# A gated expert layer on one core: layernorm 1 taken apart, the gates summed token-major

## The chip, the cores and the metric

The kernel runs on one core of one Trainium2 chip. The metric is the device time of one execution in microseconds (us), here the median of three runs of the kernel before; lower is better. Engines are named as the profile names them: PE (TensorE matmul), PEld (its weight load), DVE (VectorE), ACT (ScalarE), POOL (GpSimd), SP (the engine whose queue issues most DMAs).

## What is computed

x has 1,024 tokens of 128 features. Every token chooses 64 (expert, weight) pairs among 8 experts; its gate for expert e is the sum of the weights of the choices that name e. All experts are computed for all tokens.

```python
def _L0_xattn_ref(x, weights, ensembles, proj_in, proj_out):
    h = jax.nn.relu(jnp.einsum('edi,bsi->bsed', proj_in, x))
    o = jnp.einsum('eid,bsed->bsei', proj_out, h)
    onehot = jax.nn.one_hot(ensembles, E, dtype=x.dtype)
    gate = jnp.einsum('bks,bkse->bse', weights, onehot)
    return jnp.einsum('bsei,bse->bsi', o, gate)
...
    gate = jnp.einsum('bsd,hd->bsh', x, wg)
    up = jnp.einsum('bsd,hd->bsh', x, wu)
    h = jax.nn.silu(gate) * up
    return jnp.einsum('bsh,dh->bsd', h, wd)
...
x = x + _L0_xattn_ref(_layernorm(x, axis=-1), ctx_512, itok_BxS2xS_0_7, L0_xattn_proj_in, L0_xattn_proj_out)
x = x + _L0_ffn_ref(_layernorm(x, axis=-1), L0_ffn_w_gate, L0_ffn_w_up, L0_ffn_w_down)
```

An expert has 256 hidden units, the second layer 384. Weights of the second layer are integers times 1/127.

## The kernel before

Activations lie feature-major: 128 features on the partitions, tokens along a row. The tokens are two halves of 512 (N), and a step n (0 to 15) is one half and one expert: steps 0 to 7 take half 0, steps 8 to 15 half 1. A step has two chunks of 128 hidden units; m = 2n + c counts them, 0 to 31, and is the index of the loop on PE, ACT and DVE. Every product is made as three matmuls of rounded parts: weight high (weh) by data high, weight low (wel) by data high, weight high by data low.

For one m: first_product(m) makes a hidden tile (hid, four banks, HR), hi_hidden(m) on ACT its relu rounded (hh), lo_hidden(m) on DVE the rest (hl), and second_product(m) adds the chunk into the step's output (outp, two banks). PE's list runs first_product(m), then second_product(m - 3), since LAG is 3. After both chunks apply_gate(n) on DVE multiplies the output by the gate of each token (gated), and accumulate(n) on POOL adds it to acc, which holds x.

The gate of a token must stand on all 128 partitions. The choices lie on the partitions (64, twice, high part of the weights on the first copy and low part on the second). mask(n) on DVE makes, over 128x512, weight where the id names the expert; gate(n) on PE multiplies it by a matrix of ones, so that the sum stands on every partition; gate_copy(n) on ACT moves it to SBUF (gbc). The mask of step 2 is made on POOL (mask_in_two).

Layernorm 1 is made token-major: tiles of 128 tokens come as xt, DVE takes bn_stats and bn_aggr, POOL the reciprocal root (reciprocal_root), DVE or ACT normalise, PE turns the tile (turn_norm), ACT and DVE split it (hi_norm, lo_norm) into nh and nl. Layernorm 2 goes the same way from acc, turned first (turn_y): half 0 in one group within the loop (turned at m = 22, statistics at 22 and 23, shift at 25, turned back at 30), half 1 in two groups of 256 tokens between the products of the second layer.

POOL's list holds the low parts of the expert weights (lo_expert), the accumulates, the roots, and the low parts of the second layer's weights (lo_ffn), three pieces, one ahead of each of the accumulates of steps 11, 12 and 13. Every engine runs its own list in order, and a wait holds all that stands behind it.

The second layer goes by quarters of 256 tokens: gate_up(k) makes gate and up for a chunk of 128 units, silu(k), multiply(k), hi_prod and lo_prod split the product, down(k) sums. All loads are issued by SP, the outputs too.

## Time and profile before

| | |
|---|---|
| Median of 3 runs | 82.33 us (81.38 to 82.83) |
| Span of the profiled execution | 79.5 us |
| PE busy | 72.4 us, 91% |
| DVE busy | 69.4 us, 87% |
| ACT busy | 50.9 us, 64% |
| POOL busy | 55.5 us, 70% |
| Loaded from HBM | 4.78 MB, over by about 16 us |
| Granted TensorE clock, mean | 0.995 |

The profile is one execution; its span runs from the first to the last instruction. The time of a run is larger than the span by what lies around it. A PE busy share counts overlapping matmuls.

### The profile page before, as it was taken

The page shows a single profiled execution, that of the slowest core. Times are in us where ns is not written, and L with a number is a line of the kernel's source. Part 1 is how long each engine was busy: PE and PEld are TensorE (multiplying, and loading weights), DVE is VectorE, ACT ScalarE, POOL GpSimd, SP SyncE. Part 2 cuts the span into 40 slices and gives each one's busy share as a digit, 9 for nine tenths or more (in the row PEclk, how much of TensorE's full clock was granted, in tenths as well). Part 3 has the DMA queues.
Part 4 walks back from the last instruction along what each step waited for, and adds up shares of the span by engine and source line. Part 5 has one row for each costly group of instructions (what it writes and reads, how often), then busy time and mean ns, then how long its engine had stood idle before and what let it go on. Part 6 is the DMA issues. An engine that isn't in the chain of part 4 may idle for free.

```text
span 79.5 us, 1247 instructions
## 1 busy us (share of the span) xinstructions
PE 72.4 (91%) x361; PEld 57.8 (73%) x361; DVE 69.4 (87%) x141; ACT 50.9 (64%) x108; POOL 55.5 (70%) x58
## 2 busy tenths in 40 slices
PE   3997979999999999999989999999959999999850
PEld 3743948888687886888768876688648996999720
DVE  0484999999999999999999999999999897587960
ACT  6119657988969658787935632998502649897400
POOL 6077998999999999506326049977976498476910
PEclk9999999999999999999999999999999999999997
DMA  0999999900000000000000000000000000000131
GB/s 18 219 260 378 345 404 395 356 32 0 0 0 8 4 0 4 0 0 0 0 0 0 0 0 0 8 4 0 0 0 0 0 0 0 0 0 8 66 132 66
DMA packets 3030, 5.38 MB, mean 68 GB/s; under 512 B 336, under 2 KB 1104, under 8 KB 3024
## 3 DMA queue, kind: packets, MB, share of 16 engines
q1 hardware_dynamic: 3024, 5.31, 19.7%
q8 instruction: 3, 0.05, 0.3%
q14 instruction: 3, 0.02, 0.1%
HBM read 4.78 MB, written 0.52 MB: 67 GB/s over the span
## 4 chain that ended last, share of the span: by engine, by line
DVE 47%; PE 28%; issue 7%; ACT 5%; DMA 5%; POOL 3%; SPq 1%; ACTq 0%; DVEq 0%; POOLq 0%
DVE msk L541 16%; DVE hl L548 15%; DVE gated L558 9%; PE hid L703 6%; PE hid L707 6%; PE hid L704 5%; DMA we<-w_experts 5%; PE outp L707 3%; PE outp L703 3%; PE outp L704 2%; DVE stats L497 2%; POOL acc L311 2%; ACT weh L366 2%; ACT gbc L401 2%; DVE fh L576 1%
## 5 line engine op out<-in xcount | busy, mean ns | idle before, releaser
L311 POOL TENSOR_TENSOR acc<-acc,gated 128x512 f32<-128x512 f32 (+1 forms) x16 | 21.3, 1331 | 8.9 <-DVE gated L558 8.8
L407 ACT ACTIVATE hh<-hid 128x512 fp32r<-128x512 f32 x32 | 19.1, 601 | 7.1 <-PE hid L707 6.4
L548 DVE SCALAR_TENSOR_TENSOR hl<-hid,hh 128x512 fp32r<-128x512 f32 x32 | 21.6, 677 | 0.0
L541 DVE SCALAR_TENSOR_TENSOR msk<-ids,chl 128x512 fp32r<-128x512 int32 x15 | 19.0, 1265 | 0.0
L703 PE MATMUL hid<-nh,weh 128*128 128x512 f32 (+1 forms) x34 | 13.3, 391 | 0.4 <-ACT nh L394 0.4
L703 PE MATMUL outp<-hh,weh 128*128 128x512 f32 (+1 forms) x32 | 12.7, 396 | 0.9 <-DVE gated L558 0.9
L707 PE MATMUL hid<-nl,weh 128*128 128x512 f32 (+1 forms) x34 | 13.1, 384 | 0.1
L704 PE MATMUL hid<-nh,wel 128*128 128x512 f32 (+1 forms) x34 | 12.8, 378 | 0.0
L401 ACT ACTIVATE gbc<-gate_ps 128x512 f32<-128x512 f32 x16 | 9.6, 600 | 4.5 <-PE gate_ps L699 4.4
L707 PE MATMUL outp<-hl,weh 128*128 128x512 f32 (+1 forms) x32 | 12.4, 387 | 0.1
L266 POOL TENSOR_TENSOR wel<-we,weh 128x512 fp32r<-128x512 f32 (+1 forms) x10 | 11.6, 1173 | 1.3 <-ACT weh L366 1.2
L704 PE MATMUL outp<-hh,wel 128*128 128x512 f32 (+1 forms) x32 | 12.3, 383 | 0.0
L558 DVE TENSOR_TENSOR gated<-outp,gbc 128x512 f32<-128x512 f32 (+1 forms) x16 | 10.6, 660 | 0.0
L298 POOL TENSOR_TENSOR rstd<-veps,neg_half 128x2 f32<-128x2 f32 (+1 forms) x6 | 4.9, 812 | 6.7 <-DVE veps L505 6.5
L703 PEld LDWEIGHTS outp<-hh,weh 128*128 128x128 f32 x32 | 6.0, 188 | 3.3 <-DVE gated L558 2.2
L366 ACT ACTIVATE weh<-we 128x512 fp32r<-128x512 f32 x8 | 5.0, 630 | 4.9 <-DMA we<-w_experts 4.7
L703 PEld LDWEIGHTS hid<-nh,weh 128*128 128x128 f32 x34 | 6.4, 188 | 2.2 <-POOL wel L266 1.1
L707 PEld LDWEIGHTS hid<-nl,weh 128*128 128x128 f32 x34 | 6.4, 188 | 1.9 <-DVE nl L521 0.6
L315 POOL TENSOR_TENSOR fl<-prod,fh 128x256 fp32r<-128x256 f32 x8 | 5.9, 737 | 2.6 <-ACT fh L418 2.5
L707 PEld LDWEIGHTS outp<-hl,weh 128*128 128x128 f32 x32 | 6.0, 188 | 1.6 <-DVE hl L548 0.3
L704 PEld LDWEIGHTS hid<-nh,wel 128*128 128x128 f32 x34 | 6.4, 188 | 1.0
L703 PE MATMUL hid<-nh,wfh 128*128 128x256 f32 x24 | 7.0, 292 | 0.1
(74 smaller groups left out, 140.0 us busy)
## 6 DMA issues: line engine op xcount, KB each, us to landing
we<-w_experts SPq DMA_DIRECT2D x8, 256.0 KB, 6.3
wf<-w_ffn SPq DMA_DIRECT2D x1, 576.0 KB, 8.1
cw<-ctx_kt SPq DMA_DIRECT2D x2, 256.0 KB, 5.8
ids<-ids_kt SPq DMA_DIRECT2D x2, 256.0 KB, 6.0
acc<-x_feat SPq DMA_DIRECT2D x1, 512.0 KB, 6.5
out_feat<-res SPq DMA_DIRECT2D x4, 128.0 KB, 1.7
xt<-x_tok SPq DMA_DIRECT2D x2, 128.0 KB, 2.5
xt<-x_tok SPq DMA_DIRECT2D x1, 256.0 KB, 5.0
```

The costliest lines, as they stand in the source:

```text
L266: nc.gpsimd.tensor_tensor(wel[:, e, c], we[:, e, c], weh[:, e, c].bitcast(f32), ALU.subtract).then_inc(w_lo, parts[1] - parts[0])
L311: nc.gpsimd.tensor_tensor(a, a, gated[:, n % 2, c], ALU.add).then_inc(acc_done, 1)
L315: nc.gpsimd.tensor_tensor(fl[:, k, :], prod[:, k % PR, :], fh[:, k, :].bitcast(f32), ALU.subtract).then_inc(fl_pool_ready, 1)
L366: nc.scalar.activation(weh[:, e, :], we[:, e, :], ACT.Copy).then_inc(w_hi, 1)
L401: nc.scalar.activation(gbc[:, n % 2, :], gate_ps[:, :], ACT.Copy).then_inc(gbc_ready, 1)
L407: nc.scalar.activation(hh[:, m % HR, :], hid[m % HR][:, :], ACT.Relu).then_inc(hh_ready, 1)
L541: nc.vector.scalar_tensor_tensor(out=msk[:, n % MR, :], in0=half(ids, h), scalar=float(n % E), in1=half(chl, h).bitcast(f32), op0=ALU.is_e ...
L548: nc.vector.scalar_tensor_tensor(out=hl[:, m % HR, :], in0=hid[m % HR][:, :], scalar=0.0, in1=hh[:, m % HR, :].bitcast(f32), op0=ALU.max, ...
L558: nc.vector.tensor_tensor(gated[:, n % 2, c], step_sum(n, c), gbc[:, n % 2, c], ALU.mult).then_inc(gated_ready, 1)
L703: nc.tensor.matmul(dst, wh, xh, start=start, stop=False)
L704: nc.tensor.matmul(dst, wl, xh, start=False, stop=False)
L707: return nc.tensor.matmul(dst, wh, xl, start=False, stop=stop)
```

## The change

Layernorm 1 is taken apart. For a positive factor r, relu(r z) = r relu(z), so 1/std of a token can be left out of the expert products and multiplied into its gates. x comes only feature-major, as acc. centre_x on PE multiplies it by the matrix I - 1/128, which takes the mean away; ACT and DVE split the result into nh and nl (hi_centred, lo_centred). ACT squares it (square), PE sums the squares over the features (sum_squares), which gives the variance of each token token-major, and DVE and POOL make 1/std of it (variance, reciprocal_root(0) and (1)). The second half is centred at m = 10.

The gates are made token-major. The choices' weights and ids (as floats, float_ids) stand one above the other in wk; PE turns them (turn_choices, half 0 behind the first products, half 1 at m = 9), ACT keeps them (keep_turned). For a batch of four experts DVE makes four masks of 128x256 (mask), one sum over 1,024 elements (sum_choices) and one product with 1/std (scale_gates). PE turns the 16 gate rows (turn_gates at m = 8, 14, 20, 24), ACT copies them (gate_rows), SP writes them to DRAM, waits, and issues four loads that broadcast one row of 512 gates each to all partitions (send_gates). apply_gate waits for its load. There are no gate products, no gate copies and no mask on POOL.

The bank of the gate product goes to the outputs: outp has four banks (OR), hid three (HR). So apply_gate runs later, in runs of one per m, at m = 10 to 13, 18 to 21, 24 to 27, 29 and 30. second_product of step n waits for the gate of step n - 4. Layernorm 2 of half 0 is turned at m = 26, its statistics are at 26 and 27, its shift at 28, the turn back after the loop. Expert 0's weights come in two parts, one issued by ACT, which also issues the choices of half 0; its high parts are made on DVE. The warm-up is 4 matmuls in place of 9. The products are in the order weh nh, weh nl, wel nh. fh and fl are rings of six.

The core of the diff:

```diff
-    HR = 4
+    HR = 3
+    OR = 4
     LAG = 3
-    WARM = 9
+    WARM = 4
...
+            def send_gates(b):
+                sp.wait_ge(rows_ready, b + 1)
+                sp.dma_start(gates_dram[b], rows[:, b, :]).then_inc(rows_out[b], 16)
+                sp.wait_ge(rows_out[b], 16)
+                for i in range(EB):
+                    n = b * EB + i
+                    src = gates_dram[b, i * TPH:(i + 1) * TPH, :].rearrange("t p -> (t p)")
+                    sp.dma_start(gbc[:, n, :], src.partition_broadcast(P)).then_inc(gbc_in[n], 16)
...
+            lo_expert(0)
+            lo_expert(1)
+            lo_expert(2)
             reciprocal_root(0)
-            reciprocal_root(1)
-            for e in range(3):
+            for e in range(3, 6):
                 lo_expert(e)
             for n in range(STEPS - 1):
+                accumulate(n, slice(0, N) if n < STEPS - 2 else slice(Q, N))
                 if n == 0:
-                    lo_expert(3)
-                    lo_expert(4)
-                    mask_in_two(MASK_BY_POOL)
+                    lo_expert(6)
+                if n == 1:
+                    lo_expert(7)
+                if n == 2:
+                    reciprocal_root(1)
+                if E + 1 <= n < E + 4:
+                    lo_ffn(n - E - 1)
+                if n == E + 3:
                     reciprocal_root(2)
...
+            act.dma_start(we[:, 0, 0:CH * P], w_experts[:, 0, 0:CH * P]).then_inc(we0_in[0], 16)
+            act.dma_start(half(ids, 0)[C:P, :], half(ids_kt, 0)[C:P, :]).then_inc(ids_in[0], 16)
+            act.dma_start(half(wk, 0)[0:C, :], half(ctx_kt, 0)[0:C, :]).then_inc(wk_in[0], 16)
+            act.wait_ge(zero_ready, 1)
+            nc.scalar.activation(table[:, :], zero[:, 0:1].bitcast(f32), ACT.Silu)
+            hi_centred(0)
+            hi_centred(1)
+            float_ids(0)
+            square(0)
+            square(1)
+            hi_expert(1)
             for m in range(M):
+                hi_hidden(m)
...
+                if m in (3, 5, 7, 9, 11):
+                    hi_expert(3 + (m - 3) // 2)
+                if m == 6:
+                    float_ids(1)
+                if m == 8:
+                    gate_rows(0)
+                if m == 9:
+                    keep_turned(1)
+                if m == 10:
+                    hi_centred(2)
+                if m == 11:
+                    square(2)
...
+            def mask(b, i):
+
+                h = b // 2
+                dve.wait_ge(wkt_ready, h + 1)
...
+                w = (tr_ps[:, :].rearrange("p (t c) -> p t c", t=TPH) if b == 0 else wkt[:, h, :, :])[:, :, 0:C]
+                out = msk[:, b % 2, i, :].rearrange("p (t c) -> p t c", t=TPH)
+                nc.vector.scalar_tensor_tensor(out=out, in0=wkt[:, h, :, C:P], scalar=float(b % 2 * EB + i),
+                                               in1=w, op0=ALU.is_equal, op1=ALU.mult).then_inc(mask_ready, 1)
+
+            def sum_choices(b):
+                dve.wait_ge(mask_ready, EB * (b + 1))
+                src = msk[:, b % 2, :, :].rearrange("p e (t c) -> p (e t) c", t=TPH)
+                nc.vector.tensor_reduce(gate[:, b, :], src, AX.X, ALU.add).then_inc(gate_ready, 1)
...
+            def centre_x(q):
+                pe.wait_ge(x_in[q], 16)
+                if q == 0:
+                    pe.wait_ge(centre_ready, 1)
+                if q == 2:
+                    pe.wait_ge(wkt_ready, HALVES)
...
+            def turn_gates(b):
+                pe.wait_ge(gates_ready, b + 1)
+                if b == 1:
+                    pe.wait_ge(veps_ready, HALVES)
+                if b > 1:
+                    pe.wait_ge(rows_ready, b)
...
+                    elif n >= OR:
+                        pe.wait_ge(gated_ready, n - OR + 1)
```

DVE in the middle of the loop, before: a step of two hl, one mask and one gate multiply.

```order
L558 TENSOR_TENSOR gated<-outp0,gbc 128x512
L548 SCALAR_TENSOR_TENSOR hl<-hid1,hh 128x512
L541 SCALAR_TENSOR_TENSOR msk<-ids,chl 128x512
L521 TENSOR_TENSOR nl<-tr_ps,nh 128x512
L548 SCALAR_TENSOR_TENSOR hl<-hid2,hh 128x512
L558 TENSOR_TENSOR gated<-outp1,gbc 128x512
```

DVE now, from m = 16 (hid1) to m = 19 (the second hid1): the sum of batch 2 and the first gate multiply of the second run, both at m = 18.

```order
L565 SCALAR_TENSOR_TENSOR hl<-hid1,hh 128x512
L516 SCALAR_TENSOR_TENSOR msk<-wkt 128x256
L565 SCALAR_TENSOR_TENSOR hl<-hid2,hh 128x512
L516 SCALAR_TENSOR_TENSOR msk<-wkt 128x256
L565 SCALAR_TENSOR_TENSOR hl<-hid0,hh 128x512
L522 TENSOR_REDUCE gate<-msk 128x16
L531 TENSOR_TENSOR gates<-gate,rstd 128x16
L574 TENSOR_TENSOR gated<-outp0,gbc 128x512
L565 SCALAR_TENSOR_TENSOR hl<-hid1,hh 128x512
L574 TENSOR_TENSOR gated<-outp1,gbc 128x512
L516 SCALAR_TENSOR_TENSOR msk<-wkt 128x256
```

The gate multiply stood behind one hl; now a sum and a scaling stand in front of it where a run begins.

POOL in the second half, before: the root of layernorm 2 (rstd 128x4) ahead of the low parts of the second layer's weights (wfl).

```order
L311 TENSOR_TENSOR acc<-acc,gated 128x512 x4
L298 TENSOR_TENSOR rstd<-veps,neg_half 128x4
L311 TENSOR_TENSOR acc<-acc,gated 128x512 x2
L292 TENSOR_TENSOR wfl<-wff,wfh 128x384
L311 TENSOR_TENSOR acc<-acc,gated 128x512
L292 TENSOR_TENSOR wfl<-wff,wfh 128x384
L311 TENSOR_TENSOR acc<-acc,gated 128x512
L292 TENSOR_TENSOR wfl<-wff,wfh 128x384
```

POOL now; the seven accumulates are steps 3 to 9.

```order
L280 TENSOR_TENSOR rstd<-veps,neg_half 128x4
L288 TENSOR_TENSOR acc<-acc,gated 128x512 x7
L269 TENSOR_TENSOR wfl<-wff,wfh 128x384
L288 TENSOR_TENSOR acc<-acc,gated 128x512
L269 TENSOR_TENSOR wfl<-wff,wfh 128x384
L288 TENSOR_TENSOR acc<-acc,gated 128x512
L269 TENSOR_TENSOR wfl<-wff,wfh 128x384
L280 TENSOR_TENSOR rstd<-veps,neg_half 128x4
L288 TENSOR_TENSOR acc<-acc,gated 128x512 x2
```

The root now stands behind all three wfl.

PE at m = 23 and 24 now: the turn of the last gate batch between the second product of m = 20 (n = 10, outp2) and the first product of m = 24 (hid0).

```order
L790 MATMUL hid2<-nh,wel 128x512
L751 MATMUL outp2<-hh,weh 128x512
L752 MATMUL outp2<-hh,wel 128x512
L755 MATMUL outp2<-hl,weh 128x512
L728 MATMUL tr_ps<-ident,gates 128x128
L786 MATMUL hid0<-nh,weh 128x512
```

All products behind this row wait for it.

## Rows read from the trace of the kernel before

**Rows 1.** The page, part 1: busy us, share of the span, instructions.
```profile
PE 72.4 (91%) x361; PEld 57.8 (73%) x361; DVE 69.4 (87%) x141; ACT 50.9 (64%) x108; POOL 55.5 (70%) x58
```

**Rows 2.** Windows: stretch, busy PE, PEld, DVE, ACT, POOL, granted clock, DMA share, GB/s.
```profile
18.89:44.78 25.89, 25.41 (x113) 19.94 (x112) 25.89 (x39) 19.37 (x38) 17.86 (x13) 1.00 0.00 1
```

**Rows 3.** Timeline of ACT: start us, us, instruction, idle before and its releaser.
```profile
18.89 0.60 ACT L407 ACTIVATE hh<-hid 128x512 fp32r<-128x512 f32 x1
...
44.78 0.60 ACT L407 ACTIVATE hh<-hid 128x512 fp32r<-128x512 f32 x1
...
49.16 0.46 ACT L388 ACTIVATE xn<-tr_ps,shift,rstd 128x128 f32<-128x128 f32 x1 [2.43 <-DVE shift L511]
49.52 0.59 ACT L401 ACTIVATE gbc<-gate_ps 128x512 f32<-128x512 f32 x1
50.00 0.60 ACT L407 ACTIVATE hh<-hid 128x512 fp32r<-128x512 f32 x1
```

**Rows 4.** Timeline of PE in the second half of the loop.
```profile
43.67 0.39 PE L699 MATMUL gate_ps<-msk,ones 128*128 128x512 f32 x1
...
45.26 0.39 PE L703 MATMUL hid<-nh,weh 128*128 128x512 f32 x1
...
53.48 0.60 PE L668 MATMUL tr_ps<-ident,xn 128*128 128x128 f32 x4
53.83 0.48 PE L703 MATMUL hid<-nh,weh 128*128 128x512 f32 x1
```

**Rows 5.** Timeline of DVE: a mask beside POOL, and one without.
```profile
33.00 1.49 DVE L541 SCALAR_TENSOR_TENSOR msk<-ids,chl 128x512 fp32r<-128x512 int32 x1
...
47.18 0.68 DVE L541 SCALAR_TENSOR_TENSOR msk<-ids,chl 128x512 fp32r<-128x512 int32 x1
47.78 0.68 DVE L548 SCALAR_TENSOR_TENSOR hl<-hid,hh 128x512 fp32r<-128x512 f32 x1
```

**Rows 6.** Timeline of POOL: accumulate, root, low part of second-layer weights.
```profile
32.65 1.29 POOL L311 TENSOR_TENSOR acc<-acc,gated 128x512 f32<-128x512 f32 x1 [0.82 <-DVE gated L558]
...
46.75 1.02 POOL L298 TENSOR_TENSOR rstd<-veps,neg_half 128x4 f32<-128x4 f32 x1 [3.25 <-DVE veps L505]
...
50.45 1.47 POOL L292 TENSOR_TENSOR wfl<-wff,wfh 128x384 fp32r<-128x384 f32 x1
```

**Rows 7.** Timeline of PE: the first product of the second layer.
```profile
60.80 0.28 PE L703 MATMUL hid<-nh,wfh 128*128 128x256 f32 x1
```

**Rows 8.** Timeline of the head, all engines.
```profile
0.71 1.28 ACT L428 ACT_TABLE_LOAD   x1 [0.71 <-PEq L888]
...
1.29 4.21 PE L655 MATMUL outp<-zero 128*128 128x512 f32 x9 [1.29 <-POOL zero L324]
...
2.57 0.43 SPq L228 DMA_DIRECT2D cw<-ctx_kt  x1
2.98 0.49 DVE L497 BATCH_NORM_STATS2 stats<-xt 128x6 f32<-128x128 f32 x2 [2.98 <-DMA xt<-x_tok]
...
7.39 0.35 PE L703 MATMUL hid<-nh,weh 128*128 128x256 f32 x1 [0.40 <-ACT nh L394]
```

**Rows 9.** Timeline of DVE: the shift, and two operations of 256 elements.
```profile
48.98 0.15 DVE L511 SCALAR_TENSOR_TENSOR shift<-mv,rstd 128x4 f32<-128x4 f32 x1
...
60.51 0.43 DVE L564 TENSOR_TENSOR acc<-acc,gated 128x256 f32<-128x256 f32 x1
60.85 0.42 DVE L558 TENSOR_TENSOR gated<-outp,gbc 128x256 f32<-128x256 f32 x1
```

**Rows 10.** DMA issues: queue, instruction, count, KB each, median us to landing.
```profile
we<-w_experts SPq DMA_DIRECT2D x8, 256.0 KB, 6.3
...
out_feat<-res SPq DMA_DIRECT2D x4, 128.0 KB, 1.7
xt<-x_tok SPq DMA_DIRECT2D x2, 128.0 KB, 2.5
```

**Rows 11.** Windows, one stretch behind PE's last matmul; columns as in rows 2.
```profile
78.00:79.00 1.00, 0.00 (x0) 0.00 (x0) 0.00 (x0) 0.00 (x0) 0.00 (x0) 0.85 0.39 131
```

More of the change, by code:

```diff
@@ L110, in xattn_ffn_program @@
         wfl = sb("wfl", [P, 3 * FC * P], f32r)
-        chl = sb("chl", [P, T], f32r)
-        named = sb("named", [P, N])
-        msk = sb("msk", [P, MR, N], f32r)
-        gbc = sb("gbc", [P, 2, N])
+        wkt = sb("wkt", [P, HALVES, TPH, P])
+        msk = sb("msk", [P, 2, EB, TPH * C])
+        gate = sb("gate", [P, BATCHES, GB])
+        gates = sb("gates", [P, BATCHES, P])
+        rows = sb("rows", [GB, BATCHES, P])
+        gbc = sb("gbc", [P, STEPS, N])
         gated = sb("gated", [P, 2, N])
-        hh = sb("hh", [P, HR, N], f32r)
@@ new lines, in centre_x, with turn_choices @@
+            def centre_x(q):
[4 more added lines that the diff above has]
+                    pe.wait_ge(wkt_ready, HALVES)
+                dst, src = ((outp[2 + q][:, 0:Q], quarter(acc, q)) if q < 2 else (tr_ps[:, :], half(acc, 1)))
+                nc.tensor.matmul(dst, centre[:, :], src, start=True, stop=True).then_inc(centred, 1)
+            def turn_choices(h):
+                pe.wait_ge(ids_float, h + 1)
+                pe.wait_ge(wk_in[h], 16)
+                if h == 0:
+                    pe.wait_ge(ident_ready, 2)
+                else:
+                    pe.wait_ge(rows_ready, 1)
+                for t in range(TPH):
+                    c = h * N + t * P
+                    last = nc.tensor.transpose(tr_ps[:, t * P:(t + 1) * P], wk[:, c:c + P], ident[:, :])
+                last.then_inc(wk_turned, 1)
@@ new lines, in sum_squares @@
+            def sum_squares(h):
+                pe.wait_ge(squared, (2, 3)[h])
+                for t in range(TPH):
+                    c = h * N + t * P
+                    last = nc.tensor.matmul((outp[1], tr_ps)[h][:, 2 * t:2 * t + 2], sq[:, c:c + P], mean_col[:, :],
+                                            start=True, stop=True)
+                last.then_inc(var_done, 1)
+            def turn_gates(b):
[4 more added lines that the diff above has]
+                    pe.wait_ge(rows_ready, b)
+                nc.tensor.transpose(tr_ps[:, 0:P], gates[:, b, :], ident[:, :]).then_inc(gates_turned, 1)
@@ new lines, in turn_y @@
+            def turn_y(g):
+                if g == 0:
+                    pe.wait_ge(rows_ready, BATCHES)
+                    pe.wait_ge(acc_done, E)
+                elif g == 1:
+                    pe.wait_ge(nl_ready, BEHIND + 1)
+                    pe.wait_ge(acc_last, CH)
+                else:
+                    pe.wait_ge(gated_ready, STEPS + 1)
+                    pe.wait_ge(acc_done, STEPS)
+                for i in GROUPS[g]:
+                    last = nc.tensor.transpose(turned_tile(g, i), acc[:, i * P:(i + 1) * P], ident[:, :])
+                last.then_inc(y_turned, 1)
@@ L715, in first_products_by_quarters @@
                         w = slice(m * P, (m + 1) * P)
-                        by_hi(quarter(hid[m], q), weh[:, 0, w], wel[:, 0, w], quarter(nh, q))
+                        dst = quarter(hid[m], q)
+                        nc.tensor.matmul(dst, weh[:, 0, w], quarter(nh, q), start=True, stop=False)
                         if m == 0:
                             pe.wait_ge(nl_ready, q + 1)
-                        last = by_lo(quarter(hid[m], q), weh[:, 0, w], quarter(nl, q))
+                        nc.tensor.matmul(dst, weh[:, 0, w], quarter(nl, q), start=False, stop=False)
+                        if m == 0 and q == 0:
+                            pe.wait_ge(w_lo, 1)
+                        last = nc.tensor.matmul(dst, wel[:, 0, w], quarter(nh, q), start=False, stop=True)
                         if q == 1:
@@ L732, in first_product @@
                 w = slice(c * P, (c + 1) * P)
-                by_hi(hid[m % HR][:, :], weh[:, e, w], wel[:, e, w], half(nh, h))
-                if c == 0 and e == 0:
-                    pe.wait_ge(nl_ready, BEHIND)
-                by_lo(hid[m % HR][:, :], weh[:, e, w], half(nl, h)).then_inc(hid_done, 1)
+                dst = hid[m % HR][:, :]
+                nc.tensor.matmul(dst, weh[:, e, w], half(nh, h), start=True, stop=False)
+                nc.tensor.matmul(dst, weh[:, e, w], half(nl, h), start=False, stop=False)
+                if c == 0 and h == 0:
+                    pe.wait_ge(w_lo, 2 * e + 1)
+                nc.tensor.matmul(dst, wel[:, e, w], half(nh, h), start=False, stop=True).then_inc(hid_done, 1)
             def second_product(m):
@@ L826, in _ @@
                     second_product(m - LAG)
-                if m % CH and m > CH and m < M:
-                    gate(m // CH - 1)
+            turn_norm(0)
             last_products_by_quarters()
@@ L832, in _ @@
             gate_up(1)
-            turn_y(4)
+            turn_y(1)
             gate_up(2)
-            turn_y(5)
+            turn_y(2)
             gate_up(3)
```

569 lines of the change are left out of this document (281 added, 288 removed).

## The prediction

> **What bounds the kernel now.** I read the page first. PE is busy 72.4 us of 79.5, DVE 69.4 [rows 1]; PE's matmul times overlap, so 91% does not say that PE sets the pace. The windows, cut at two points of the expert loop, show DVE busy for the whole of the 25.89 us between 18.89 and 44.78, and PE for 25.41 [rows 2]. These borders are ACT instructions: the ninth hh (m = 8) starts at 18.89 and the one of m = 24 at 44.78 [rows 3]; 16 passes of the loop take 25.89 us, 1.62 each. The timelines say why. PE starts one 128x512 matmul every 0.228 us (43.67 to 45.26 is seven starts, 1.59) [rows 4], so the six products of a pass need 1.37 and the gate product of every second pass 0.23: 1.48. DVE does per two passes two hl (0.60 apart), one gate multiply (0.60) and one mask. A mask takes 0.68 when it runs alone (47.18) but 1.49 where POOL's accumulate of 1.29 began before it (33.00 beside 32.65), both operands in SBUF [rows 5, 6]; so 3.2 us for two passes. DVE is the bound in the loop, by 0.14 a pass over PE. After the loop the first gate_up product starts at 60.80; from there to the end are 18.7 us [rows 7].
>
> **The change, part by part.** Times are from the profiled execution, span 79.5; the median of the runs shown is 82.33, 2.83 more, and I carry the difference over. I write T(m) for the start of first_product(m) on PE. Its tile stands 0.46 (two more starts) + 0.39 (one matmul, [rows 4]) = 0.85 later; ACT makes hh in 0.60 and DVE hl in 0.60, when both are free. PE by itself makes a pass in 1.37.
>
> *The head.* The layernorm chain before the first product (7.39) goes, the first x quarter is there at 2.98 as now, and the warm-up is 4 matmuls, not 9 in 4.21 us [rows 8]. But ACT's list becomes the head: three DMA issues (0.43 each) from 0.71, the table load 1.28 and its use 0.20 until 3.5, then two nh (0.4 each for half the size of a 0.60 copy, the second after its quarter and a slow centre product, by 5.2), the ids cast 0.6, two squares 0.4 each, weh 1 at 0.6: 7.2. Then hh(0), the wkt copy and hh(1) at the 0.48 at which ACT's instructions follow each other (49.52 to 50.00) and weh 2: 9.3. POOL's wel 2 (1.3, an operation of the accumulate's size) is there at 10.7, and first_product(4) needs it for its third matmul: T(4) = 10.2. Four passes and turn_gates(0) later T(8) = 15.9 and hh(8) starts at 16.7, 2.2 ahead of now [rows 3, 8]. Here I choose by ACT's chain; PE alone would be 1 us earlier, and DMA landings later than now 1 us later.
>
> *What leaves and comes on PE.* The 16 gate products leave with PE's own waits for them. Between m = 8 and 24 come four transposes (0.35 to 0.44: x4 at 53.48, the next product at 53.83), the centre product of 512 columns, four sums of squares (two columns each, 0.3), three gate transposes (0.11 each). For the centre product no row exists: an f32r product of its size takes 0.23 [rows 4], the nearest f32 operation, a transpose, 0.11 per 128 columns, 0.44. I take 0.44. Sum 1.5. The Trainium skill, "FP8 and Floating Point Precision", section TensorE Precision Notes, says true FP32 makes four passes; an estimate from it is 0.9, and the sum would be 0.5 more.
>
> *What comes on DVE.* Sixteen masks of 256 elements (0.34 each, the step from 60.51 to 60.85 of an operation of that size; up to 1.2 beside POOL), four reductions of 1,024 elements, four scalings (0.15, as the shift). The reduction has no row: 0.60 is 512 elements and 0.34 is 256 [rows 5, 9], so 0.26 per 256: 1.12; were it to handle two elements a step, 0.6. With 32 hl and 14 gates DVE has some 40 us of work in the loop, where it now has no room at all between 18.89 and 44.78 [rows 2]; it is no longer full. That hides the masks. It does not hide the order in which things are handed over, and there are seven places where PE waits for something that DVE or ACT can only begin after the tile of the pass just before:
> - m = 9: turn_choices(1) waits for the gate rows 0, behind hh(8) on ACT: 0.85 + 0.60 + 0.35 = 1.8 after T(8), PE is there at 1.37: **0.4**.
> - m = 10: centre_x(2) waits for the wkt copy, behind hh(9) and weh: 0.85 + 0.60 + 0.60 + 0.60 = 2.65 against 1.37: **1.3**.
> - m = 11: second_product(8), fifth step, reuses bank 0 and waits for gated 0; behind T(10) lie 0.85, hh 0.60, nh 0.60, nl 0.60, gate 0.60 = 3.25; PE is there after three products, 2.05: **1.2**.
> - m = 12: wel 6 is on POOL behind accumulate(0): 1.27 + 1.27 (1.29 is the accumulate's row, less where they follow each other) after gated 0, PE's third matmul wants it 1.15 after it: **1.4** [rows 6].
> - m = 14: turn_gates(1) waits for variance(1): 0.85 + 0.60 + hl 0.60 + gate 0.60 + 0.15 = 2.8 against 1.37: **1.45**.
> - m = 19: second_product(16) waits for gated 4, which DVE does at m = 18 behind hl, reduction and scaling: 0.85 + 0.60 + 0.60 + 1.12 + 0.15 + 0.60 = 3.9 against 2.05: **1.9**.
> - m = 24: turn_gates(3) waits for the gates summed at m = 23: 0.85 + 0.60 + 0.60 + 1.12 + 0.15 = 3.3 against 1.37: **2.0**.
>
> Together 9.65. So m = 8 to 24 takes 16 x 1.37 + 1.5 + 9.65 = 33.1 against 25.9: **+7.2**.
>
> *From m = 24 to the first gate_up.* gated 8 ends at T(24) + 2.65. DVE now applies gates at m = 24, 25, 26 and 27, and POOL must do accumulate 8 to 11 (1.27 each) with three lo_ffn (1.45) between them, and only then the reciprocal root (1.02): 5.1 + 4.35 + 1.0 = 10.45, that is T(24) + 13.1 [rows 6]. The statistics are there long before: gate 11 and they follow hl(27), so T(24) + 4.5 + 2.05 + 0.60 + 1.0 = 8.2, and root could be done at 9.2. shift_of(0) stands on DVE at m = 28, in front of hl(29), gate 12 and hl(30), and ACT's normalise in front of hh(29); both stop for it. That is the wait that costs ACT 2.43 us now (xn at 49.16 behind the shift at 48.98) [rows 3, 9]. PE has drained at about T(24) + 11.4. Then four xn and three hh follow each other: 4 x 0.36 + 3 x 0.48 after T(24) + 13.25 gives 16.1, turn_norm(0) 0.44, the twelve last products 1.44: gate_up(0) at T(24) + 18.1, 17.25 after hh(24), against 60.80 - 44.78 = 16.0 now: **+1.2**.
>
> *The tail* is the same work in other banks. But gate 14, the two halves of gate 15 and acc follow on nl, and turn_y(1) waits for them: 0.60 + 0.34 x 4 = 2.0 after gate_up(0), PE is there after 1.44: **+0.6**.
>
> *DRAM round trip.* Each batch writes 8 KB and reads four broadcasts of 256 KB. Bounds: 1.7 (a store) + 0.43 + 2.5 (a 128 KB load) = 4.6, and 1.7 + 0.43 + 6.3 (a 256 KB load in a full queue) = 8.4 [rows 10]. The queue is empty by then: I take 4.6 to 5. Batch 0 has 5.7 us from its rows to gate 0, batch 1 has 7.0, the others more. So nothing; at 8.4 it would be 2.7 + 1.4.
>
> **Sum:** -2.2 + 7.2 + 1.2 + 0.6 = +6.8; span 86.3, time 82.33 + 6.8 = 89.1.
>
> **Rivals.**
> 1. *PE sets the pace (faster).* The bet of the shorter PE list: 1.37 a pass, start 2 us earlier. If none of the hand-overs cost anything, 9.65 and the end's 4.15 (18.1 less 8 x 1.37 + 0.44 + 0.68 + 0.44 + 1.44) go: 75.3. For it: DVE's sum is smaller and the output ring is four banks. Against: PE runs through the list in order, and 0.85 + 0.60 are rows, not choices. It decides where over half of the 13.8 us of waits is hidden; less than 5.4 left and the time is faster by 2%.
> 2. *Waits partly hidden (same).* Half hidden: 82.2.
> 3. *PE's clock falls (slower still).* The hole of 3 us at T(24) + 11.4 and the next before turn_norm are longer than any stall now. Now the granted clock is 1.00 (2.4 GHz) as long as PE works and 0.85 between 78 and 79, when PE does nothing any more [rows 11]. In the head nine warm-up matmuls took 0.47 each, twice 0.228 [rows 8]. If 4 us of products go at that pace after the hole, +2: 91.1. "TensorE: Matmul & The Clock Gate", section What's actually happening, of the Trainium skill states the rule: activity releases the clock, idleness brings it back. By it this rival would come true; the rows show the fall only after PE's work is over.
> 4. *The round trip is long:* 8.4 us, +4: 93.2.
>
> **How the numbers follow.** Forecast 0.57, rival 3 0.18, rival 4 0.07, rival 1 0.10, rival 2 0.08. A measurement here tells about 2%, 80.7 to 84.0, from no change. Faster 0.10, same 0.08, slower 0.82. The forecast's own bounds: head 1 either way, reductions 0.5 less each at two places, centre 0.5 more, mask collisions 0.7 more, the end 1: 86 to 91.5. With rivals 3 and 4 the range goes up to 93.0; down to 85.0 for waits that overlap more than I let them. Left out are rivals 1 and 2.
>
> **What would show it.** Right: hh(8) at 16 to 17.5; hh(8) to hh(24) about 33 us; PE idle before turn_gates(3), before second_product(16) and second_product(8) with DVE named, before centre_x(2) with ACT; POOL busy without a gap from gated 8 to the root; ACT's xn idle over 4 us behind the shift. Wrong: a pass near 1.4 to 1.5 throughout, DVE's reduction near 0.6, gated waiting for DMA of gbc, a granted clock under 1.0 after the hole, or a first product later than 5.

## The result, and the profile after

| | before | after |
|---|---|---|
| median of the runs | 82.13 us (81.38 to 82.83) | 95.5 us (94.45 to 96.13) |
| span of the profiled execution | 79.5 us | 93.4 us |
| mean granted clock in it | 1.00 | 0.936 |
| hh(8) to hh(24) | 25.89 us [rows 2, 3] | 38.05 us |
| hh(24) to the first gate_up | 16.0 us [rows 3, 7] | 18.66 us |

The median before is here that of four runs; ahead of the prediction three were on record, with 82.33. The changed kernel is slower by a factor of 1.166, interval 1.159 to 1.173. The forecast was 89.1 with 85 to 93: the direction is right, the size is outside the range. Some executions of most of these kernels take 2 to 6 us longer at a lower mean clock (in the traces of experiments 1 and 4 the granted clock falls once more, between 28 and 43 us); the ratios leave them out, so where a median holds such runs I go by the ratio and the lower runs, and a gain counted from 95.5 may be up to 0.4 us smaller than it says, as the three lower runs of the changed kernel average 95.15.

The page of the kernel after, parts 1, 2 and 5 (columns as in [rows 1]; in part 2 a digit is a tenth of a fortieth of the span, in part 5 a group's busy time and mean, then the idle time ahead of it and what ended it):

```profile
PE 76.4 (82%) x366; PEld 60.8 (65%) x366; DVE 60.5 (65%) x126; ACT 43.9 (47%) x97; POOL 47.9 (51%) x57
...
PE   4899999985755849982999279999936999999960
...
PEclk9999999999999999999589966999997599999996
...
L288 POOL TENSOR_TENSOR acc<-acc,gated 128x512 f32<-128x512 f32 (+1 forms) x16 | 20.0, 1252 | 29.0 <-DVE gated L574 28.7
L565 DVE SCALAR_TENSOR_TENSOR hl<-hid,hh 128x512 fp32r<-128x512 f32 x32 | 21.9, 685 | 17.6 <-ACT hh L402 17.5
L402 ACT ACTIVATE hh<-hid 128x512 fp32r<-128x512 f32 x32 | 19.1, 600 | 29.2 <-PE hid L790 29.1
```

DVE has 8.9 us less work than in [rows 1], and every engine is idle more. ACT waits for PE, DVE for ACT, POOL for DVE: the work goes round in a chain and no engine is full. PE's digits show the holes, and PEclk three dips, each behind a hole. The windows, columns as in [rows 2]:

```profile
17.98:56.03 38.05, 28.48 (x114) 21.08 (x113) 25.11 (x43) 14.99 (x31) 15.07 (x12) 0.93 0.25 84
...
44.00:48.00 4.00, 4.00 (x12) 3.05 (x12) 2.00 (x4) 0.74 (x2) 2.51 (x2) 0.57 0.01 2
52.00:56.00 4.00, 1.76 (x5) 1.48 (x6) 2.15 (x4) 0.00 (x0) 0.00 (x0) 0.78 0.42 145
56.00:60.00 4.00, 4.00 (x17) 3.21 (x17) 2.42 (x4) 1.35 (x3) 1.29 (x1) 0.79 0.18 44
68.00:72.00 4.00, 1.99 (x8) 1.25 (x8) 2.97 (x6) 2.97 (x7) 1.30 (x2) 0.91 0.00 0
72.00:76.00 4.00, 4.00 (x25) 4.00 (x24) 2.98 (x7) 0.98 (x2) 2.68 (x3) 0.66 0.00 0
```

In the loop PE works 28.5 of 38.05 us, where it worked 25.41 of 25.89 [rows 2]. Which instructions it stood at is in its timeline (start, duration, instruction, idle before and releaser); these are the rows with a wait between hh(8) and the first gate_up:

```profile
18.86 0.63 PE L711 MATMUL tr_ps<-ident,wk 128*128 128x128 f32 x4 [0.23 <-ACT rows L383]
21.96 1.10 PE L700 MATMUL tr_ps<-acc,centre 128*128 128x512 f32 x2 [1.09 <-ACT wkt L379]
26.41 0.47 PE L751 MATMUL outp<-hh,weh 128*128 128x512 f32 x1 [1.29 <-issue]
28.96 0.50 PE L790 MATMUL hid<-nh,wel 128*128 128x512 f32 x1 [1.16 <-POOL wel L262]
33.91 0.30 PE L728 MATMUL tr_ps<-ident,gates 128*128 128x128 f32 x1 [1.47 <-DVE veps L505]
43.80 0.64 PE L751 MATMUL outp<-hh,weh 128*128 128x512 f32 x1 [2.01 <-DVE gated L574]
54.23 0.47 PE L728 MATMUL tr_ps<-ident,gates 128*128 128x128 f32 x1 [2.32 <-DVE gates L531]
69.21 0.50 PE L751 MATMUL outp<-hh,weh 128*128 128x512 f32 x1 [1.67 <-ACT hh L402]
71.24 1.09 PE L747 MATMUL tr_ps<-ident,xn 128*128 128x128 f32 x4 [0.80 <-ACT xn L389]
```

The first seven are the seven places of the prediction, m = 9, 10, 11, 12, 14, 19 and 24, with the releasers that it named (at 26.41 the row says "issue"; gated 0 ended at 26.31). Counted as the working counts, from the start of the last product plus its 0.228 to the next start, they are 0.4, 1.25, 1.46, 1.32, 1.64, 2.17 and 2.47 us: 10.7 against 9.65.

### The profile page after: what moved, and what is told of

Its sections match the earlier page's. It is cut to its first block, busy times and chain, and to the rows that moved or that the text cites. A ratio compares the mean times of both kernels' runs of the same rounds, so it can differ in the third digit from the quotient of the medians.

```text
span 93.4 us, 1240 instructions
## 1 busy us (share of the span) xinstructions
PE 76.4 (82%) x366; PEld 60.8 (65%) x366; DVE 60.5 (65%) x126; ACT 43.9 (47%) x97; POOL 47.9 (51%) x57
## 4 chain that ended last, share of the span: by engine, by line
PE 45%; issue 15%; POOL 12%; ACT 11%; DVE 9%; DMA 4%; SPq 0%; POOLq 0%; ACTq 0%; DVEq 0%
PE outp L751 7%; PE outp L755 7%; PE outp L752 6%; ACT hh L402 5%; POOL acc L288 5%; PE hid L790 5%; POOL wel L262 4%; PE hid L786 4%; DMA acc<-x_feat 4%; PE hid L787 4%; DVE gated L574 3%; DVE gate L522 3%; PE hid L751 3%; PE hid L755 2%; PE hid L752 2%
## 5 line engine op out<-in xcount | busy, mean ns | idle before, releaser
L751 PE MATMUL outp<-hh,weh 128*128 128x512 f32 (+1 forms) x34 | 14.5, 425 | 5.0 <-DVE gated L574 2.0
L752 PE MATMUL outp<-hh,wel 128*128 128x512 f32 (+1 forms) x34 | 14.0, 413 | 0.0
L786 PE MATMUL hid<-nh,weh 128*128 128x512 f32 x30 | 13.7, 458 | 0.0
L790 PE MATMUL hid<-nh,wel 128*128 128x512 f32 x30 | 12.4, 414 | 1.3 <-POOL wel L262 1.2
L787 PE MATMUL hid<-nl,weh 128*128 128x512 f32 x30 | 12.3, 409 | 0.0
L752 PEld LDWEIGHTS outp<-hh,wel 128*128 128x128 f32 x34 | 7.3, 214 | 1.2
L516 DVE SCALAR_TENSOR_TENSOR msk<-wkt 128x256 f32<-128x256 f32 x12 | 7.1, 592 | 0.0
L280 POOL TENSOR_TENSOR rstd<-veps,neg_half 128x4 f32<-128x4 f32 (+1 forms) x5 | 4.5, 893 | 2.2 <-DVE veps L547 1.1
L389 ACT ACTIVATE xn<-tr_ps,shift,rstd 128x128 f32<-128x128 f32 x6 | 2.7, 466 | 5.6 <-DVE shift L553 5.6
L751 PE MATMUL hid<-nh,wfh 128*128 128x256 f32 x18 | 5.3, 292 | 0.0
```

What stands on the lines that cost most here:

```text
L516: nc.vector.scalar_tensor_tensor(out=out, in0=wkt[:, h, :, C:P], scalar=float(b % 2 * EB + i), in1=w, op0=ALU.is_equal, op1=ALU.mult).then ...
L751: nc.tensor.matmul(dst, wh, xh, start=start, stop=False)
L752: nc.tensor.matmul(dst, wl, xh, start=False, stop=False)
L786: nc.tensor.matmul(dst, weh[:, e, w], half(nh, h), start=True, stop=False)
L787: nc.tensor.matmul(dst, weh[:, e, w], half(nl, h), start=False, stop=False)
L790: nc.tensor.matmul(dst, wel[:, e, w], half(nh, h), start=False, stop=True).then_inc(hid_done, 1)
```

## The experiments

Eleven kernels. "Changed" is the kernel after the change; all compute what it does: experiments 1 and 10 only add products with zeros, experiment 9 repeats a write. A stretch is named by its ends: hh(m) is the start of ACT's hh of pass m, gate_up the first product of the second layer.

### 1. Keep TensorE busy in the holes

```diff
+            def keep_busy(count, bank, semaphore, value):
+                pe.wait_ge(semaphore, value)
+                for _ in range(count):
+                    nc.tensor.matmul(bank[:, :], zero[:, 0:P], zero[:, :], start=True, stop=True)
...
                 if m == 24:
+                    keep_busy(9, tr_ps, rows_ready, 3)
```

and likewise 8 of them at m = 19, 7 ahead of second_product(29) and 4 ahead of turn_norm(0).

> The changed kernel with 28 matmuls of zeros more, put where PE sat still for 2 us: 8 before second_product(16), 9 before turn_gates(3), 7 before second_product(29), 4 before turn_norm(0), into banks that nothing reads then. All waits stay. Theory A (the holes of over 2 us let TensorE's clock fall to 1.2 GHz, and the products behind them run at 0.43 in place of 0.23 us): the granted clock stays at 1.00 in 44 to 48, 54 to 58 and 71 to 75, the starts behind the holes are 0.23 apart, and the kernel is 3.5 to 4.7 us faster than the changed one (95.5), 91 to 92. Theory B (only the waits count, products at half speed are hidden by the next wait anyway): under 1 us faster, 94.5 to 95.5.

Ratio 1.115, interval 1.103 to 1.128, that is 91.1 us: 4.0 less than the 95.15 of the changed kernel's lower runs. The windows of its trace, columns as in [rows 2]:

```profile
32.00:36.00 4.00, 3.11 (x8) 2.03 (x8) 1.36 (x3) 1.01 (x2) 1.00 (x2) 0.50 0.00 0
...
44.00:48.00 4.00, 3.83 (x18) 2.82 (x17) 3.88 (x7) 1.48 (x4) 1.12 (x1) 1.00 0.01 5
...
52.00:56.00 4.00, 3.60 (x17) 2.64 (x16) 3.71 (x7) 0.60 (x1) 1.34 (x1) 1.00 0.73 249
...
72.00:76.00 4.00, 3.35 (x28) 3.12 (x27) 3.35 (x9) 1.55 (x4) 3.11 (x3) 1.00 0.00 0
```

The clock is 1.00 at all three places. From hh(19) to the first gate_up this takes 28.45 us, in the changed kernel 32.87: 4.4 us, and the holes are still there, only filled. So up to the first gate_up the lower clock costs 4.4 us in the changed kernel; of these the stretch behind gate_up gives back 0.8 (it takes 19.5 us here and 18.7 there). In the profiled execution the clock fell at 28 to 38 us instead, where no filler stood.

### 2. lo_ffn earlier on GpSimd

```diff
-                if E + 1 <= n < E + 4:
-                    lo_ffn(n - E - 1)
+                if 4 <= n < 7:
+                    lo_ffn(n - 4)
```

> The changed kernel with the three lo_ffn on POOL behind accumulate 4, 5 and 6 in place of 9, 10 and 11. Theory A (POOL's list ahead of the root of layernorm 2 holds shift_of(0), and with it hh(29) and the last products): root and shift come about 1.8 us earlier (68.0 to 66.2), the hole of PE before second_product(29) all but closes, and if the clock then stays up the last products take 1.4 in place of 2.6: 3.0 to 3.6 us faster than 95.5, about 92. Without the clock's share 1.8 to 2.1. Theory B (PE would wait there for something else, or it is given back in the tail): under 0.7 us.

92.0 us in the two lower runs, 3.4 less. The root on POOL and ACT's xn come without lo_ffn in front of them:

```profile
64.43 1.02 POOL L280 TENSOR_TENSOR rstd<-veps,neg_half 128x4 f32<-128x4 f32 x1
...
65.68 0.46 ACT L389 ACTIVATE xn<-tr_ps,shift,rstd 128x128 f32<-128x128 f32 x1 [3.15 <-DVE shift L553]
```

xn follows hh(28) by 3.7 us, not 5.4, and hh(24) to gate_up falls from 18.66 to 15.93. More went than the backlog: the hole ahead of second_product(29) is gone, and the granted clock is 1.00 from 68 to 76 us, where it was 0.91 and 0.66. Two things more stand in its windows and PE's timeline:

```profile
44.00:48.00 4.00, 4.00 (x19) 3.25 (x19) 3.23 (x7) 1.34 (x3) 4.00 (x4) 1.00 0.02 4
...
53.33 0.33 PE L728 MATMUL tr_ps<-ident,gates 128*128 128x128 f32 x1 [3.06 <-DVE gates L531]
```

The first dip of the clock is missing behind an unchanged hole of 2.18 us at m = 19, where the edit cannot have done it, since the first lo_ffn comes only behind that hole; and the wait ahead of turn_gates(3) is 3.22 us where it was 2.47. So the 3.4 us are not the price of this edit alone.

### 3. Gate ahead of the sum

```diff
+                if 18 <= m < 22:
+                    apply_gate(m - 14)
                 if m == 18:
                     sum_choices(2)
                     scale_gates(2)
-                if 18 <= m < 22:
-                    apply_gate(m - 14)
```

with turn_gates(2) and (3) and their copies one pass later (m = 21 and 25).

> The changed kernel with apply_gate(4) ahead of the sum of batch 2 within m = 18, turn_gates(2) and its copy at m = 21 in place of 20, turn_gates(3) and its copy at 25 in place of 24. Theory A (each hand-over costs what stands between tile and hand-over; a hole under about 1.5 us leaves the clock up): 1.4 us less wait at m = 19, 1.37 less at the turn of batch 3, and the products behind both at full speed, 1.5 and 1.6 more: 5.5 to 6 us faster than 95.5, about 89.7. Theory B (hand-overs only): 2.7 to 2.8 faster, about 92.7. Theory C (the waits only move to the gate loads from DRAM, as batch 3's rows leave one pass later): under 1 us faster, and gated waits for the load of gbc.

Ratio 1.088, interval 1.079 to 1.097: 88.9 us, 6.6 less. PE's timeline at the two places and ahead of second_product(29):

```profile
42.30 0.50 PE L751 MATMUL outp<-hh,weh 128*128 128x512 f32 x1 [0.65 <-DVE gated L574]
...
51.74 0.33 PE L728 MATMUL tr_ps<-ident,gates 128*128 128x128 f32 x1 [1.51 <-DVE gates L531]
...
63.77 0.50 PE L751 MATMUL outp<-hh,weh 128*128 128x512 f32 x1 [0.82 <-ACT hh L402]
```

The waits go from 2.17 and 2.47 to 0.81 and 1.67 and the clock is 1.00 in every window up to 88 us. The hole ahead of second_product(29) shrinks too, from 1.82 to 0.97, and the third dip stays out. From hh(8) to gate_up this takes 50.0 us for 56.7. Of the 6.7 us the two waits are 2.2 and the third 0.85; what is left, 3.7, is the clock, less a new wait of 0.33. The stretch behind gate_up gives back 0.9.

### 4. Both of these

The edits of 2 and 3 in one kernel.

> The edits of the last two together. If their gains lie on one path and do not overlap, the sum: 8.5 to 9.6 us faster than 95.5, 86 to 87. If the second only moves what the first removes: about 89.

The gains do not add up: 89.3 us in the two lower runs, no better than experiment 3. Each of 2 and 3 had counted the third dip of the clock as its own; with experiment 3 it is gone already, and what lo_ffn adds is 1.3 us of backlog (hh(28) to gate_up 8.8 for 10.1 us), less 0.6 that it costs ahead of turn_gates(3) (2.26 for 1.67): lo_ffn keeps POOL busy beside DVE's masks of batch 3, and the four take 2.75 us, the longest 1.29, where they took 2.15 in experiment 3. These figures are from stretches of its trace in which the clock is 1.00. The missing 1.1 us beyond that may lie in the clock, 0.98 in the two lower runs and 1.00 in those of 3; no trace of them exists, so this stays open.

### 5. Only the early places

PE: turn_gates(0) at m = 6, turn_choices(1) at 8, turn_gates(1) at 13, sum_squares(1) at 15. DVE: gating of 0 to 3 one pass earlier and ahead of lo_centred(2), variance(1) at 15. ACT's copies move with the turns. POOL, where wel 6 had stood behind the accumulate:

```diff
             for n in range(STEPS - 1):
-                accumulate(n, slice(0, N) if n < STEPS - 2 else slice(Q, N))
                 if n == 0:
                     lo_expert(6)
-                if n == 1:
+                accumulate(n, slice(0, N) if n < STEPS - 2 else slice(Q, N))
+                if n == 0:
                     lo_expert(7)
-                if n == 2:
+                if n == 3:
                     reciprocal_root(1)
```

> Only the steps between m=6 and m=15 are moved as in the full rearrangement, the rest stays as in the changed kernel. Theory A: the five waits at m=9 to m=14 (0.4, 1.25, 1.46, 1.32, 1.64: 6.1 us) go, the two of 2.2 and 2.5 us at m=19 and m=24 stay with the falls of the clock behind them; time 95.5 - 6 = 89 to 90, and no execution shows the clock falling between 28 and 40 us. Theory B (VectorE would be the next to be late, so most of the early waits only move to m=19): 93 to 95.

Ratio 1.066, interval 1.058 to 1.074: 87.3 us, 8.2 less, more than expected. hh(8) to hh(14) takes 9.64 us, where it took 17.02; PE's own pace would be 8.2. The waits at m = 19 and 24 are as they were (2.17 and 2.61), but only the second has a dip of the clock behind it, as the windows show:

```profile
36.00:40.00 4.00, 1.99 (x9) 1.46 (x9) 3.86 (x7) 1.01 (x2) 1.60 (x2) 1.00 0.01 2
...
48.00:52.00 4.00, 4.00 (x14) 3.04 (x13) 1.90 (x4) 1.34 (x3) 1.28 (x1) 0.57 0.13 31
```

The third dip is missing too (the hole ahead of second_product(29) is 1.00 us). So the 8.2 us are the five waits and two dips less, and the first of the two had the same hole in front of it. One of its four runs took 90.4 at a clock of 0.935, so that the clock never falls elsewhere was too much to say.

### 6. The whole order redone

The edits of 5 and of 2, and: turn_gates(3) at m = 25, DVE's gating of 4 to 7 at m = 17 to 20 with gate 4 ahead of the sum, masks at 13 to 16 and 18 to 21, sum(2) at 17, sum(3) at 22, shift_of(0) at 29, normalise in pairs at m = 30 and 31.

> The changed kernel with every step of the new chain moved to where its input is ready: on TensorE the turn of the x rows, the choices, the centre product, the turns of batches 1 and 2 and the squares' sum each one or two passes later or behind work that lets them be served; on VectorE the sum over the eight gates is put behind the gating of the passes that wait for it; lo_ffn of three choices on GpSimd ahead of the root. Nothing is computed differently. Theory A (the whole excess is order: a PE that stands in a queue behind a turn or a product whose input is late, and the clock that falls behind such waits): the waits of 0.4, 1.25, 1.46, 1.32, 1.64, 2.2 and 2.5 us go, 10.8 in all, with the 4.5 us of lower clock; PE then runs at its pace of 1.37 us a pass, first gate_up product at 56 to 58 us (74.7 in the changed kernel), span 75 to 77, time 77 to 79, under the 82.2 of the kernel before. Theory B (VectorE's and ScalarE's added work does not fit between the passes, wherever it is put; the waits come back at other places): gate_up at 63 or later, time 84 to 88.

80.5 us; ratio to the kernel before 0.9865, interval 0.982 to 0.991. Fifteen of the changed kernel's 95.5 us were order. hh(8) to hh(24) takes 25.17 us and gate_up comes at 59.00, 1.8 ahead of [rows 7]. It missed the 77 to 79 that were expected, and the windows and the timelines of POOL, DVE and PE say where:

```profile
40.00:44.00 4.00, 3.73 (x17) 2.78 (x16) 4.00 (x7) 1.40 (x3) 4.00 (x4) 1.00 0.74 223
44.00:48.00 4.00, 3.03 (x15) 1.95 (x15) 3.96 (x7) 1.14 (x3) 1.27 (x2) 1.00 0.11 41
...
40.58 1.29 POOL L288 TENSOR_TENSOR acc<-acc,gated 128x512 f32<-128x512 f32 x1
...
40.86 1.29 DVE L516 SCALAR_TENSOR_TENSOR msk<-wkt 128x256 f32<-128x256 f32 x1
...
45.29 0.33 PE L732 MATMUL tr_ps<-ident,gates 128*128 128x128 f32 x1 [0.83 <-DVE gates L531]
```

DVE is full there: hl, a gating, a mask in each pass, and a mask beside POOL takes 1.29 us where it takes 0.41 alone. The sum then comes late and PE stands 1.0 us at 44.3. A wait of 0.8 more stands at 61.4, in the tail.

### 7. Refined once, and again

Masks and sums of batches 2 and 3 one or two passes earlier, turn_gates(2) at m = 19, the gating of 12 at 28, and gate 14 ahead of lo_norm(0):

> The rearranged kernel (80.5) with three more moves, nothing computed differently: the masks and the sum of batch 2 and 3 one or two passes earlier into VectorE's idle time at 26 to 34 us (0.67, 0.54, 0.30, 0.34), so that the sum of batch 3 no longer stands at 43.82 in the stretch where VectorE is full; the gating of choice 12 one pass earlier; the gating of choice 14 ahead of the low half of the norm (VectorE idle 0.97 there). Theory A (what is left over the best hand-made estimate are those waits: 0.42, 1.0, 0.31 us at 42 to 47 and 0.8 at 61.4): 1.5 to 2 us faster than the rearranged kernel, 78.5 to 79.2. Theory B (VectorE is full there whatever the order, and the waits come back elsewhere): within 0.5 of 80.5.

79.9 us, ratio 0.972: 0.65 better than experiment 6, not 1.5. The waits at 44.3 and 61.4 are gone, but one of 0.82 came at m = 19 and one of 1.71 at the end, where the shift, at m = 29 since experiment 6, now stood behind one gating more:

```profile
57.48 0.66 PE L755 MATMUL tr_ps<-ident,xn 128*128 128x128 f32 x4 [1.71 <-ACT xn L389]
```

So the shift goes in front of hl(29):

```diff
-                if m == 29:
+                if m == 28:
                     shift_of(0)
```

> The refined kernel (79.9) with one VectorE instruction moved, the shift of the first norm one low half earlier (rstd is there at 53.86, the shift stood behind hl until 54.48 and ended at 55.41), nothing computed differently. Theory A (the 1.71 us for which TensorE waits for xn at 57.5 hangs on that place in VectorE's queue): xn starts at about 54.2 instead of 55.44, the wait falls to about 0.5, time 78.7 to 79.0. Theory B (ScalarE's queue or the root on GpSimd decides): 79.5 or more.

78.84 us; ratio 0.9688, interval 0.9625 to 0.9751: 3.1% faster than the kernel before. In its trace (windows, PE's timeline):

```profile
17.96:43.19 25.23, 24.40 (x109) 19.19 (x108) 23.49 (x41) 14.84 (x29) 17.82 (x15) 1.00 0.39 123
...
55.42 0.66 PE L755 MATMUL tr_ps<-ident,xn 128*128 128x128 f32 x4 [0.38 <-ACT xn L389]
```

The wait fell as expected, to 0.38, and hh(8) to gate_up from 40.70 to 39.39 us. The gain over the kernel before is in hh(24) to gate_up (14.16 for 16.0 us), in the head (0.9 in this execution, 0.2 in that of the kernel refined once, whose head is the same), and in the loop it is 25.23 for 25.89.

### 8. One hole, made on purpose

Experiment 6 with turn_gates(3) and its copy one pass earlier, at m = 24.

> The rearranged kernel, in which the granted clock is 1.00 from 0 to 76 us, with the turn of batch 3 on TensorE (and its copy on ScalarE) one pass earlier, so that TensorE stands there for its sum: the wait of 1.0 us becomes one of about 2.3, all else as it was. Theory A (a wait of 2.2 to 2.5 us is enough by itself for the clock to fall behind it): a stretch of 3 us with the granted clock at 0.5 to 0.6 behind the hole, and the first gate_up product 2.5 to 3 us later than its 59.00 (1.3 for the wait, 1.5 for the clock); time 82.5 to 83.5. Theory B (in the changed kernel it was the waits before it that counted, or the fall costs little): clock 1.00, at most 1.3 us later, 80.5 to 81.9.

83.05 us, 2.5 more. PE's timeline and the windows:

```profile
41.74 0.39 PE L759 MATMUL outp<-hl,weh 128*128 128x512 f32 x1
44.87 0.33 PE L732 MATMUL tr_ps<-ident,gates 128*128 128x128 f32 x1 [2.74 <-DVE gates L531]
...
45.51 0.40 PE L794 MATMUL hid<-nh,wel 128*128 128x512 f32 x1
...
46.49 0.63 PE L759 MATMUL outp<-hl,weh 128*128 128x512 f32 x1
...
45.00:46.00 1.00, 1.00 (x5) 0.81 (x6) 0.42 (x1) 0.06 (x1) 0.00 (x0) 0.93 0.00 0
46.00:47.00 1.00, 1.00 (x4) 0.74 (x3) 0.43 (x1) 0.68 (x2) 0.00 (x0) 0.50 0.00 0
```

hh(8) to hh(24) takes 27.71 for 25.17 us, and gate_up comes 43.0 us behind hh(8) for 40.4. The hole was expected at 2.3 us and is 2.9. One hole of this size, in a kernel whose clock was 1.00 until 76 us without it, brings the granted clock to 0.50, the 1.2 GHz level, from about 46.0 to 49.3; products then start 0.43 apart instead of 0.228. Theory A holds.

### 9. The gates written twice

```diff
                 sp.wait_ge(rows_out[b], 16)
+                sp.dma_start(gates_dram[b], rows[:, b, :]).then_inc(rows_out[b], 16)
+                sp.wait_ge(rows_out[b], 32)
```

> The changed kernel with the write of each gate row to DRAM made twice, one after the other, before the broadcast is loaded: the trip gets longer by one landed write, about 1.7 us. Theory A (the trip is not on the path; gating waits for VectorE's own queue and PE for the turns): within 0.5 us of the changed kernel, no wait of gated on the broadcast above 0.5 us. Theory B (the trip is what gating waits for, the rival of a long DRAM round trip): four batches later by 1.7 us each, of which at least the first and the last show, +2 to +6 us.

96.1 us, 0.6 more than the changed kernel where at most 0.5 was expected, and 57.2 for 56.7 us from hh(8) to gate_up, though with the dips of the clock at other places (one from 32 to 39 us, none behind m = 19), so that this says little by itself. For batch 0, in the timelines of SP's queue and DVE:

```profile
19.19 0.34 SPq L224 DMA_DIRECT2D gates_dram<-rows  x1
20.56 0.31 SPq L226 DMA_DIRECT2D gates_dram<-rows  x1
21.92 1.76 SPq L231 DMA_DIRECT2D gbc<-gates_dram  x4
...
26.09 0.68 DVE L576 TENSOR_TENSOR gated<-outp,gbc 128x512 f32<-128x512 f32 x1
```

Each write adds 1.36 us and the gating at 26.09 still follows its neighbour without a wait. In the whole trace no instruction of DVE waits for a load of gbc. The trip is off the path; the 0.6 is within what single runs of the changed kernel differ by.

### 10. Nine warm-up products

WARM = 9 instead of 4 in the changed kernel.

> The changed kernel with the nine warm-up products of the kernel before in place of its smaller number. Theory A (the head is set by the x load and the table load, not by PE): first product within 0.3 us of 5.4, time within 1 us of the changed kernel. Theory B (fewer warm-up products left PE at the lower clock for a stretch at the start, which costs): 1 to 2 us faster.

95.05 us, the same within the spread. But the first product comes at 6.94 us, where it came at 5.38: it was expected within 0.3 of 5.4, so PE's warm-up does hold the head when it is nine long. The profiled execution shows another thing: its loop begins 1.2 us later (hh(8) at 19.22), but the clock stays at 1.00 from 44 to 48 and from 72 to 76, with holes of 2.17 and of 1.64 plus 1.06 us in front (2.17 and 1.82 plus 1.07 in the changed kernel):

```profile
44.00:48.00 4.00, 2.92 (x13) 2.39 (x14) 3.19 (x7) 0.85 (x3) 2.65 (x2) 1.00 0.01 2
72.00:76.00 4.00, 3.33 (x28) 3.16 (x27) 3.41 (x9) 1.39 (x4) 2.75 (x3) 1.00 0.00 0
```

hh(8) to gate_up takes 53.7 instead of 56.7 us. So two dips are worth some 3 us, in line with experiment 1, and a hole of 2.2 us brings a dip in one execution and none in another.

## Why the prediction was wrong

**The head: direction right, size off.** Forecast -2.2, measured -0.9 (hh(8) at 17.98). ACT's list was the right chain; its steps were about 1 us too short. The second x quarter landed at 4.7, weh 2 was done at 10.34 and not 9.3, wel 2 at 11.79 and not 10.7, and first_product(4), begun at 11.12, waited for it at its third matmul, as the working had it. In the traces of experiments 1 to 4 and 9, with the same head, hh(8) lies between 17.3 and 18.4, so one execution places it only to half a microsecond.

**m = 8 to 24: right in its places, too small.** Forecast 33.1 us, measured 38.05. All seven waits came, in order and with their releasers. Their sum was 10.7, not 9.65; the longest two, m = 19 and 24, were each 0.3 to 0.5 too small, where the reduction takes 1.20 for the 1.12 taken and the rest is spread over the five steps in front of them. The centre product takes 0.94 us, not the 0.44 chosen (from 21.96 to the second product behind it, at 23.13, less one start of 0.228). It is two instructions in the trace, and the other sum, with the 0.9 estimated from the Trainium skill's page "FP8 and Floating Point Precision", section TensorE Precision Notes (true FP32 makes four passes), is borne out. The squares' sums took 0.81 us for eight products of two columns, not 0.3. Together these make 2.1 of the 5.0 us missing. The clock makes 2.2: hh(19) to hh(24) takes 14.21 us, and 12.04 in experiment 1. The last 0.7 is not placed in full; some of it is that PE's first start behind a hole takes 0.30 to 0.34 and not 0.228 (26.41 to 26.71, 28.96 to 29.30).

**The step that failed: rival 3, its price and its place.** The working let the clock fall only behind holes "longer than any stall now", after the loop, at +2 us and with a chance of 0.18, and kept it out of the forecast. It fell behind three holes, two of them inside the loop, of 2.17, 2.47 and 1.82 us plus 1.07; experiment 1 prices the three at 4.4 us up to gate_up, experiment 8 shows that one hole, of 2.9 us, is enough, and in experiment 3 waits of 0.81 and 1.67 at the same places leave it at 1.00. With 4.4 the forecast would have stood at 93.5. The Trainium skill, "TensorE: Matmul & The Clock Gate", section What's actually happening, states that activity releases the clock and idleness brings it back; by it the rival should have been part of the forecast, since the waits of 1.9 and 2.0 us that the working had found were idleness of the same kind, and longer than any stall of the kernel before, whose longest in the loop and up to gate_up is 1.06 us (PE at 58.66, counted in the same way). That the execution profiled had all three dips is in part chance: behind the hole at m = 19 four other traces show none (the last section).

**m = 24 to gate_up: mechanism right.** Forecast 17.25, measured 18.66. POOL's queue was the chain, as its timeline and those of DVE and ACT show:

```profile
58.09 1.29 POOL L288 TENSOR_TENSOR acc<-acc,gated 128x512 f32<-128x512 f32 x1 [6.13 <-DVE gated L574]
...
66.00 1.01 POOL L269 TENSOR_TENSOR wfl<-wff,wfh 128x384 fp32r<-128x384 f32 x1
66.97 1.01 POOL L280 TENSOR_TENSOR rstd<-veps,neg_half 128x4 f32<-128x4 f32 x1
...
68.02 0.16 DVE L553 SCALAR_TENSOR_TENSOR shift<-mv,rstd 128x4 f32<-128x4 f32 x1 [2.61 <-POOL rstd L280]
...
68.22 0.46 ACT L389 ACTIVATE xn<-tr_ps,shift,rstd 128x128 f32<-128x128 f32 x1 [4.79 <-DVE shift L553]
```

From accumulate 8 to the end of the root are 9.9 us, where the working had 10.45: lo_ffn takes 1.0 us here, not the 1.47 of [rows 6], but gate 9 came 0.9 late behind slow products. The excess of 1.4 is the clock. In experiment 1, without dips, the stretch takes 16.41, 0.8 under the forecast; of the 2.25 more here, some 0.8 is the end of the second dip, ahead of gated 8, and the rest the third, over the last products. Experiment 2 took the backlog away, and xn came 1.7 us sooner behind hh(28).

**The tail** was forecast +0.6 and is +0: 18.7 us as in [rows 7], because DVE's last gates ran while the slow last products did. In the five traces without the third dip (experiments 1, 2, 3, 5 and 10) it is 19.5 to 19.6 us, +0.8 to +0.9, so the working had this nearly right.

**DRAM round trip: off the path, as forecast.** Write to issue of the loads 1.37 us, broadcast 3.8 us to landing (median of 16), 5.2 in all against the 4.6 to 5 taken; rival 4 is out by experiment 9.

**What lies outside the span** was taken as 2.83 us, the median less one execution's span. In the runs of this case it is 1.8 to 1.9 (95.22 against 93.4); the other 1.0 was the difference between that execution and the median one. It made the forecast 1.0 too high and hid part of the miss.

**The rivals.** Rival 1, that PE sets the pace, was false for this kernel, and for this order of instructions only: 75.3 was its price, and the same operations in another order give 78.8. The lighter work in its new order does pay; it was handed over at the wrong places. What the kernel before would gain if its own lists were gone over in the same way, no run shows.

In figures: the span grew by 13.9 and not 6.8. Head 1.3, waits 1.1, longer PE operations 1.0, clock 4.4, minus 0.6 in the tail and 0.1 elsewhere (0.7 more in the loop, 0.8 less behind it) make the 7.1.
